# TensorE multiplies the identity by itself where it waits, in the prologue and in the pass behind the main loop of a fused decoder layer

### What is the reference?

```python
# self attention: top 32 of 128 scores in each row are kept
xn = layernorm(x)
q, k, v = xn @ Wq.T + bq, xn @ Wk.T + bk, xn @ Wv.T + bv
scores = q @ k.T / sqrt(128)
x = x + softmax(top32(scores)) @ v @ Wo.T + bo
# cross attention, 16 heads of 8 features, keys and values from ctx
xn = layernorm(x)
x = x + softmax(Q(xn) @ K(ctx).T / sqrt(8)) @ V(ctx)
# feed-forward by 8 experts (128 -> 512 -> 128), each row by the one expert of its largest affinity
f = layernorm(x)
e = argmax(f @ centroids.T)
y = f + relu((norm(f) * gamma[e] + beta[e]) @ w1[e] + b1[e]) @ w2[e] + b2[e]
a = sigmoid(f @ centroids[e])
x = x + a * y + (1 - a) * f
```

### What was edited?

`stay_busy(n)` issues n fp32 matmuls of the 128 x 128 identity with itself into `s2_bank`, which no other work uses at those places and whose result is never read. They wait for nothing and signal nothing. They stand in TensorE's stream: 16 before the first wait for weights (once the identity is made), 2 to 13 at places of the three prologue passes, 24, 3 and 8 in pass NG, and 40 between the last pass and the feed-forward.

```diff
+            def stay_busy(n):
+
+                for _ in range(n):
+                    pe.matmul(s2_bank[:, 0:128], ident[:, :], ident[:, :], start=True, stop=True)
+
...
-                    for part in ((context, cross_keys, xn_rows, cross_values, queries, probs_rows, attention, self_keys,
-                                  self_scores, xn2_rows, self_values, cross_queries),
-                                 (xn_rows, context, queries, cross_keys, self_keys, cross_values, self_scores,
-                                  self_values, probs_rows, attention))[g + 2]:
+                    for part, busy in (((context, 2), (cross_keys, 0), (xn_rows, 0), (cross_values, 0), (queries, 13),
+                                        (probs_rows, 2), (attention, 0), (self_keys, 2), (self_scores, 6), (xn2_rows, 0),
+                                        (self_values, 0), (cross_queries, 0)),
+                                       ((xn_rows, 0), (context, 0), (queries, 0), (cross_keys, 0), (self_keys, 0),
+                                        (cross_values, 0), (self_scores, 3), (self_values, 2), (probs_rows, 2),
+                                        (attention, 0)))[g + 2]:
                         part()
+                        stay_busy(busy)
...
                     if g == -1:
 
-                        for u in range(4):
+                        for u in range(2):
+                            s1(0, 0, u)
+                        stay_busy(4)
+                        for u in range(2, 4):
                             s1(0, 0, u)
                         xn2_rows()
+                        stay_busy(2)
                         hmax_rows(0, 0)
...
                     pe.matmul(cross_bank[:, 0:D], wv[:, :], wo_t[:, :], start=True, stop=True)
+                    stay_busy(4)
                     pe.wait_ge(s["bv_made"], 1)
...
                 step(2, queries, probs_rows)
+                if g == -3:
+                    stay_busy(2)
                 step(3, attention, self_keys)
+                if g == -3:
+                    stay_busy(2)
                 expert_bias(1)
+                if g == NG:
+                    stay_busy(24)
                 step(4, self_scores, feats_rows)
+                if g == -3:
+                    stay_busy(2)
+                if g == NG:
+                    stay_busy(3)
                 step(5, self_values, affinities)
                 expert_bias(2)
+                if g == NG:
+                    stay_busy(8)
                 step(6, nothing, xn2_rows)
                 step(7, nothing, cross_queries)
                 expert_bias(3)
 
+            pe.wait_ge(s["consts_made"], 5)
+            stay_busy(16)
             pe.wait_ge(s["qk_loaded"], N_QK)
             passes(pe, run)
+            stay_busy(40)
             ffn_tensor(pe)
```

### Where does the old version spend its time?

One profiled execution on the slowest core, in us unless ns is written; L12 is line 12 of the kernel. 1 busy time (PEld: TensorE's weight loads), 2 busy tenths in 40 slices (PEclk: granted clock), 3 DMA queues, 4 the chain that ended last, 5 costly groups with the idle time before them and its releaser, 6 DMA issues.

```text
span 471.4 us, 11273 instructions
## 1 busy us (share of the span) xinstructions
PE 372.1 (79%) x3459; PEld 242.8 (52%) x3460; DVE 309.9 (66%) x1222; ACT 229.8 (49%) x479; POOL 257.5 (55%) x363
## 2 busy tenths in 40 slices
PE   1767788988987996898897897887942199999990
PEld 1435433544553563464453543454622199988990
DVE  2285956588788787689789766666255056665660
ACT  1134622556665564566666564443320176666650
POOL 5843631035456389289588586682768134444441
PEclk9996955999999899799999999999885599999996
DMA  5010105800000001001001110010002433323310
GB/s 135 28 46 0 47 0 152 261 2 24 24 1 24 2 22 48 1 13 47 13 13 36 34 39 25 9 39 1 24 23 79 149 86 98 86 79 85 94 55 1
DMA packets 26307, 22.93 MB, mean 49 GB/s; under 512 B 3971, under 2 KB 23559, under 8 KB 26256
## 3 DMA queue, kind: packets, MB, share of 16 engines
q1 hardware_dynamic: 21600, 15.12, 11.4%
q0 software_dynamic: 2784, 6.37, 3.9%
q10 hardware_dynamic: 1872, 0.81, 0.6%
HBM read 14.73 MB, written 8.01 MB: 48 GB/s over the span
## 4 chain that ended last, share of the span: by engine, by line
PE 32%; DVE 27%; issue 14%; POOL 10%; ACT 5%; DVEq 4%; SPq 2%; DMA 2%; another core or an unknown queue 1%; POOLq 0%; ACTq 0%
PE s_bank L1272 8%; DVE neg_hmax L831 5%; DVE self_room L823 4%; DVEq L335 3%; DVE best L817 3%; PE s_bank L358 2%; PE pvt_bank L1297 2%; ACT weights L1077 2%; POOL routed_rows L668 2%; DVE stats L531 2%; PE self_bank L1241 2%; PE att_bank L369 2%; DVE q_room L384 2%; POOL rstd L577 2%; PE cross_bank L1236 2%
## 5 line engine op out<-in xcount | busy, mean ns | idle before, releaser
L831 DVE TENSOR_REDUCE neg_hmax<-s_bank 128x4 f32<-128x512 f32 x128 | 82.4, 685 | 50.0 <-PE s_bank L1261 49.7
L1077 ACT ACTIVATE weights<-s_bank 128x512 f32<-128x512 f32 x128 | 69.6, 595 | 72.0 <-PE s_bank L1277 65.8
L1261 PE MATMUL s_bank<-k_room,q_room 32*128 32x512 f32 x256 | 86.2, 685 | 1.4 <-DVE neg_hmax L831 1.4
L1272 PE MATMUL s_bank<-q_room,k_room 32*128 32x512 f32 x256 | 75.1, 664 | 1.1 <-POOL q_room L651 1.1
L434 POOL DMA_INDIRECT out<-x_in,q_room x39 | 37.8, 970 | 57.9 <-DVE x_in L398 55.0
L657 POOL TENSOR_TENSOR x<-x_bv,attended 128x128 f32<-128x128 f32 x32 | 14.6, 456 | 89.3 <-DVE attended L858 89.2
L1297 PE MATMUL pvt_bank<-weights,xv 128*32 128x128 f32 x1024 | 49.6, 287 | 9.0 <-ACT weights L1077 7.6
L384 DVE TENSOR_TENSOR q_room<-s_bank,b_cols 128x512 f32<-128x512 f32 x39 | 27.0, 692 | 35.3 <-PE s_bank L358 31.1
L1297 PEld LDWEIGHTS pvt_bank<-weights,xv 128*32 128x32 f32 x1024 | 21.7, 110 | 40.8 <-ACT weights L1077 37.0
L358 PE MATMUL s_bank<-k_room,self_room 128*128 128x128 f32 x312 | 42.5, 281 | 0.0
L577 POOL TENSOR_TENSOR rstd<-var_eps,minus_half 128x4 f32<-128x4 f32 x24 | 24.7, 1030 | 30.2 <-DVE var_eps L538 29.4
(11 more groups left out here) (171 smaller groups left out, 780.9 us busy)
## 6 DMA issues: line engine op xcount, KB each, us to landing
q_room<-routed_rows SPq DMA_DIRECT2D x39, 130.0 KB
w<-in_w SPq DMA_DIRECT2D x16, 256.0 KB, 5.4
x_in<-in_x SPq DMA_DIRECT2D x8, 256.0 KB, 2.8
ctx_in<-in_ctx SPq DMA_DIRECT2D x8, 256.0 KB
routed_rows<-blank SPq DMA_DIRECT2D x5, 130.0 KB
out<-x_in,q_room POOLq DMA_INDIRECT x39
routed_rows<-blank ACTq DMA_DIRECT2D x4, 130.0 KB
routed_rows<-pay,slot POOLq DMA_INDIRECT x32
```

The source lines that it names most:

```text
L831: dve.tensor_reduce(neg_hmax[:, first:first + 4], bank.rearrange("p (h k) -> p h k", k=S), AX.X, ALU.max, negate=True).then_inc(s["s1_max" ...
L1077: act.activation(weights[:, u, :], s2_bank[:, (u % 2) * GS:(u % 2 + 1) * GS], ACT.Exp, scale=HEAD_SCALE).then_inc(s["s2_exp"], 1)
L1261: pe.matmul(s1_bank[:, (u % 2) * GS:(u % 2 + 1) * GS], natural(q_nat, g, j, strip(u)), masked(k_masked, K_RING, g, j, strip(u)), start=Tru ...
L1272: pe.matmul(s2_bank[:, (u % 2) * GS:(u % 2 + 1) * GS], natural(k_nat, g, j, u), masked(q_masked, Q_RING, g, j, u), start=True, stop=False)
```

### How long did it take before?

| | |
|---|---|
| median of 3 runs | 475.06 us (474.94 to 477.33) |
| the profiled execution | 473.16 us |
| its span, first to last instruction | 471.4 us |
| mean granted TensorE clock | 0.908 |
| PE busy (matmuls) | 372.1 us, 79% of the span |
| DVE busy | 309.9 us, 66% |
| ACT busy | 229.8 us, 49% |
| POOL busy | 257.5 us, 55% |

### Did it help?

| | before | after |
|---|---|---|
| median | 476.13 us (474.94 to 477.33, 4 runs) | 467.2 us (465.9 to 468.25, 4 runs) |
| span of the profiled execution | 471.4 us | 465.0 us |
| mean granted TensorE clock | 0.908 | 0.948 |
| PE busy | 372.1 us, 79% | 394.4 us, 85% |

A forecast was written before the change was run, and what follows sets the result against it. The prediction took the prologue to be one serial chain through TensorE, mostly at half clock with idle gaps. Gains of 10 us there and 2 behind the main loop gave 475 - 12 = 463; it predicted 463.5 us, range 458.5 to 469.

The forecast's parts named there:

- 10 from the prologue: Prologue up to 85 us and 71 to 77 us: full clock saves some 14 us, counted as 10 after cover and overruns.
- 2 from behind the main loop: Behind the main loop: transposes 0.5, affinities 0.9 and first routed tiles about 1.3 us saved, 0.7 given back: 2 us.
- The fillers keep the clock at 2.4 GHz: Prologue: fillers fill TensorE's idle time between chain steps, so the clock should stay at 2.4 GHz instead of mostly half.
- the 14 us that full clock was said to take off the matmuls: Prologue: about 26 us of half-clock matmuls plus a stretch of some 5.5 us would lose some 14 at full clock.
- 13 fillers just fit the gap of 3.78 us: Prologue: 13 fillers at 0.29 us each are 3.8 us, just the 3.78 us gap they stand in.
- The first 16 run in idle time: Kernel start: the first 16 fillers run from about 2 us, in idle time before the first transposes at 9.0 us.
- Transposes and affinities behind the main loop save 1.4 us, 8 fillers give 0.7 back: Behind the main loop: transposes lose 0.5 us, affinities 0.9; 8 fillers, 2.3 us in a 1.4 gap, give 0.7 back.
- The first routed tiles save 1.3 us: Behind the main loop: the first routed tiles lose about 1.3 us.
- The main loop stays as it is: Main loop: it stays as it is, as does the feed-forward, with no gain or loss counted.

### Why was the prediction right, and where it missed?

The forecast was 463.5 us, from a gain of 12 us: 10 from the prologue and 2 from behind the main loop. Measured were 467.2 against 476.13 us. The time lay within the range and the cause was the one named, but both terms were too large: the first came out at 7.25 us in the profiles, and of the second no more than about 1 us shows.

**The main cause.** The matmuls of the prologue, which lie on one chain with evictions, norms and top-k steps, went from half clock to full clock in most places. Four fp32 score matmuls took 2.08 us at 18.4 us before and 1.16 us at 16.4 us after, and the same instruction that started at 95.54 us, in the first passes of the main loop, started at 88.29 us: 7.25 us. With the prologue's fillers alone the kernel took 469.39 us (0.9869 of before), with the later fillers alone 475.73 us (0.9996). With fillers of one column instead of 128, at the same places, these matmuls stayed at 2.08 us and the kernel took 478.97 us (one run, against 475.1 before): neither the instructions nor their order bring the gain. The Trainium skill ("TensorE: Matmul & The Clock Gate", section "Part 1: The HAM clock gate") says of the clock that "the default state is throttled, and activity releases the throttle". The traces agree: the first transposes took 1.08 us before and 0.63 us behind 16 fillers.

**"The fillers keep the clock at 2.4 GHz": only where they cover the gaps.** The forecast allowed for some places with a low clock, but not for as many. The granted clock was 0.50 at 24 to 26, 62 to 64 and 74 to 76 us, after gaps of 2.10, 2.11 and 1.91 us that had no filler or too few. With 7, 7 and 6 more fillers in those gaps the gain at the same instruction rose from 7.25 to 11.51 us. So the forecast of 10 us for the prologue was a fair size for a prologue at full clock; this change covers the gaps less well than was taken for granted. Of the 14 us that full clock was said to take off the matmuls, 4 were set down for what VectorE covers, for fillers that overrun and for low clock together. With the gaps filled 2.5 were missing and with the change as it is nearly 7; how much of that VectorE covers was not told apart.

**"13 fillers just fit the gap of 3.78 us": they did not.** The gap shrank while the fillers ran partly at half clock: they took 3.93 us, and the transposes behind them started at 32.52 us though VectorE had the probabilities ready at 31.54, about 1.0 us earlier, as its timeline in the changed kernel shows:

```profile
30.15 1.39 DVE L952 TENSOR_SCALAR self_room<-self_room,prob_inv 128x128 f32<-128x128 f32 x4
```

At full clock, with the other gap filled, the same 13 took 3.06 us, 0.24 us each where the forecast had 0.29, and ended 1.87 us before their gap did.

**"The first 16 run in idle time": held.** They ended 1.01 us before the transposes could start. Alone they are worth little: the kernel with only these 16 gained 1.61 us at the same instruction, where a kernel without any filler in the prologue had 1.03.

**"Transposes and affinities behind the main loop save 1.4 us, 8 fillers give 0.7 back": the fillers took all of it back.** The two steps took 0.66 and 1.07 us instead of 1.11 and 1.87. But the 8 fillers ran partly at half clock and took 3.64 us: the next step, the counts of the routing, waited for them from 352.94, when its input was ready, to 354.92, 2.0 us where 0.7 were set down (the forecast's own figures, 2.3 us of fillers in a gap of 1.4, would give 0.9). Counted from the last transposes of the main loop, the counts started 0.68 us later than before and not 0.7 us earlier.

Earlier counts did not shorten the run either. With the 8 fillers taken out they started 1.19 us earlier than before by the same measure, and the kernel took 467.86 us, no less than with them. The first routed rows are loaded only when, among others, four stores of blank rows by SyncE are done. These end last in the chains of waits, and they took 6.87 us before, 5.53 in the changed kernel and 8.68 without the 8 fillers. The forecast took the chain over TensorE for the only one that counts there. The stretch also differs by itself: from the last transposes of the loop to the second tile of routed rows it was 28.44 us in the changed kernel and 28.26 before, but 29.16 and 30.17 in two kernels with fillers in the prologue only, whose code there is that of the kernel before. Why SyncE needs 0.70 us for each small instruction there, and whether GpSimd's eight stores of routed rows (1.28 us apart) hold it up, was not tried and stays open.

**"The first routed tiles save 1.3 us": about right.** From the second transpose of routed rows to the first-layer matmuls of the third tile it was 380.32 - 375.39 = 4.93 us before and 374.00 - 370.02 = 3.98 after, 0.95 less. It was 5.17 and 5.71 us in the two kernels with fillers in the prologue only, and 3.98 in both others with all fillers there. It is about the 0.85 us that the two profiles differ by behind the loop. The timed runs can't resolve it.

**"The main loop stays as it is": true of its work, not of each run.** Between two profiles the distance in the loop stays the same to a few hundredths over long stretches and jumps by 0.2 to 2.4 us where one of them has a stretch at half clock. Between the profile before and that of the changed kernel these jumps go both ways and sum to a loss of 1.70 us. The profiles differ by 6.4 us and the medians by 8.9 because the profiled run of the kernel before, at 473.16 us, was faster than all four timed ones; the changed kernel's, at 466.77, was near its median.

### What carries over to other kernels?

Where TensorE's matmuls on a serial chain take twice their time elsewhere in the same kernel, filler matmuls in its idle time can give that back: here 7.25 us, and 11.51 when three open gaps were filled too. Check in the new trace that each filler group ends before what it waits with, since a group at half clock takes twice its time, and that no gap between them is left open. Before counting a faster step behind a loop, look at what else the wait behind it needs: here the blank stores of SyncE, which took 5.5 to 8.7 us from kernel to kernel, stood last ahead of the rows. Profile a stretch in more than one kernel with the same code in it before reading a difference of 1 us from it.

### What did the runs show of the hardware?

The clock can be at half while TensorE is busy without a break. The windows of the changed kernel:

```profile
346.00:349.00 3.00, 1.32 (x12) 1.13 (x11) 1.71 (x11) 0.00 (x0) 1.78 (x5) 1.00 0.00 0
349.00:352.00 3.00, 2.82 (x20) 2.63 (x21) 0.45 (x3) 0.60 (x1) 3.00 (x3) 0.90 0.00 0
352.00:355.00 3.00, 3.00 (x19) 2.99 (x19) 0.81 (x5) 0.20 (x1) 2.36 (x4) 0.53 0.12 44
```

TensorE was busy for 1.32 of the 3 us before 349 us, without a break from 349.2 us on, and at half clock for nearly all of 352 to 355. The clock fell after the gap and not in it, and the 8 fillers behind it took 0.46 us each (3.64/8) instead of the 0.28 of the three before them (0.83/3).

The granted clock in the profile can read 1.00 where matmuls run at half of it. In the kernel before it reads 1.00 up to 30 us, though four score matmuls at 18.41 us took 2.08 us, the length of half clock, and with fillers of one column it is the same. There only the matmuls' length tells the clock.

Which stretches of the main loop run at half clock differs from run to run of nearly the same code, each worth 0.2 to 2.4 us. With identical prologues the scores of the fourth group started 7.25, 8.37 and 7.54 us earlier than before in three kernels (the changed one, the one without late fillers and the one without the 8). The Trainium skill ("TensorE: Matmul & The Clock Gate", section "Part 1: The HAM clock gate") says that the number of slow matmuls at a kernel's start differs between runs of one kernel. The traces fit it: the first 16 fillers, which nothing precedes, took 5.27 to 6.53 us in five kernels that begin with the same code. The 1.1 us may be of that kind, but no run here profiles one kernel twice.
